# A chain of graph and dense layers on one core: inner activations of the first dense layer formed one chunk ahead of their outputs

## What was changed

* The gathered rows no longer have a place for each tile in `BIG` but a ring of 15 tiles (three chunks). From tile 15 on, GpSimd waits at the start of a chunk until the chunk three before it is transposed (`g0_tp`).
* Both transposes of a tile go to the two halves of bank 0, and the product over heads goes to `SW` (`HPROD`), so that bank 1 and `XS` are free.
* After the scores of chunk 0, VectorE forms the layer norm of chunk 0. TensorE transposes it after the projections of chunk 1 (`early_turn`), ScalarE copies it into the upper half of `HT2` (`early_xt`).
* The eight inner steps of chunk 0 (`early_hidden`) stand behind the projections of chunk 1 (step 0), chunk 2 (1, 2, 3), chunk 3 (4, 5, 6) and chunk 4 (7); their gelus stand on ScalarE behind `root("f0", c)` for c = 1, 2 and 3, ahead of the next Exp. Each step from the second on waits for the gelu of the one before.
* In the dense layer the order becomes inner steps of chunk 1 (with `select` between them), outputs of 0, inner steps of 2, outputs of 1, ..., inner steps of 4, outputs of 3, `slotsT`, outputs of 4. Inner activations alternate between two places of `BIG` (`act_at`).
* VectorE forms the layer norms of chunks 1 and 2 ahead of the selection, and those of 3 and 4 behind the outputs of 0 and 1. Roots, degrees and waits move by one chunk accordingly.

The diff, cut to its core:

```diff
-        FROM_ROW, FROM_COL = BIG[:, 0:NT * D], BIG[:, NT * D:2 * NT * D]
-        XTR = HT2[:, 0:KB * CW]
+        XTR, XT0 = HT2[:, 0:KB * CW], HT2[:, KB * CW:2 * KB * CW]
+        RAW = 3 * CH
+        HPROD = SW[:, 2 * CH * D - CH * D:2 * CH * D]
...
+        def from_row(t):
+            return BIG[:, t % RAW * D:(t % RAW + 1) * D]
+
+        def from_col(t):
+            return BIG[:, (RAW + t % RAW) * D:(RAW + t % RAW + 1) * D]
+
+        def early_bank(k):
+            return PB[(1, 7)[k % 2]]
+
+        def act_at(c):
+            at = 0 if c % 2 else 2 * RAW * D
+            return BIG[:, at:at + 8 * CW]
...
-                for buf, n in ((FROM_COL, t), (FROM_ROW, NT + t)):
-                    g.indirect_dma_start(out=buf[:, t * D:(t + 1) * D], out_offset=None, in_=a["x"],
+                if t >= RAW and t % CH == 0:
+                    g.wait_ge(sem("g0_tp"), t - RAW + CH)
+                for buf, n in ((from_col(t), t), (from_row(t), NT + t)):
+                    g.indirect_dma_start(out=buf, out_offset=None, in_=a["x"],
                                          in_offset=bass.IndirectOffsetOnAxis(ap=IDN[:, n:n + 1], axis=0)).then_inc(sem(f"g0_in{t // CH}"), 16)
...
-                        mm = pe.transpose(PB[k][:, b * P:(b + 1) * P], buf[:, t * D + b * P:t * D + (b + 1) * P], IDENT[:, :])
+                        mm = pe.transpose(PB[0][:, k * D + b * P:k * D + (b + 1) * P], buf[:, b * P:(b + 1) * P], IDENT[:, :])
...
+            def early_turn(j):
+                pe.wait_ge(sem("xs"), j + 1)
+                pe.wait_ge(sem("xt"), AHEAD + j + 1 - (1 if j == 0 else 2))
+                for b in range(KB):
+                    mm = pe.transpose(early_bank(j)[:, b * P:(b + 1) * P], XS[:, j * D + b * P:j * D + (b + 1) * P], IDENT[:, :])
+                mm.then_inc(sem("tp"), 1)
+
+            def early_hidden(h):
+                if h:
+                    pe.wait_ge(sem("f0_act"), h)
+                for s in range(2):
+                    for b in range(KB):
+                        mm = pe.matmul(early_bank(s)[:, 0:HALF], WA[:, b * 1024 + h * P:b * 1024 + (h + 1) * P],
+                                       XT0[:, b * CW + s * HALF:b * CW + (s + 1) * HALF], start=(b == 0), stop=(b == KB - 1))
+                mm.then_inc(sem("f0_hid"), 1)
+
             pe.wait_ge(sem("g0_weights"), 1)
             turn_pair(0)
-            for t in range(NT):
-                if (t + 1) % CH:
-                    turn_pair(t + 1)
-                project_pair(t)
-                if (t + 1) % CH == 0 and t + 1 < NT:
-                    turn_pair(t + 1)
+            for c in range(NC):
+                for j in range(CH):
+                    if j + 1 < CH:
+                        turn_pair(c * CH + j + 1)
+                    project_pair(c * CH + j)
+                if c == 1:
+                    for j in range(CH):
+                        early_turn(j)
+                    pe.wait_ge(sem("ld_f0"), 16 * 6)
+                    pe.wait_ge(sem("xt"), AHEAD + CH)
+                for h in ((), (0,), (1, 2, 3), (4, 5, 6), (7,))[c]:
+                    early_hidden(h)
+                if c + 1 < NC:
+                    turn_pair((c + 1) * CH)
...
-                    if c and h < 2:
-                        pe.wait_ge(sem(f"{st}_out"), (c - 1) * CH + (2, CH)[h])
+                    if c > 1 and h < 2:
+                        pe.wait_ge(sem(f"{st}_out"), (c - 2) * CH + (2, CH)[h])
...
                 def output(c, j):
+                    if c + 1 < NC and j in (0, 2):
+                        pe.wait_ge(sem(f"{st}_act"), (c + 1) * 8 + 7 + j // 2)
                     for h in range(8):
-                        mm = pe.matmul(f0_bank(j)[:, 0:D], HT[:, h * CW + j * P:h * CW + (j + 1) * P], WB[:, h * D:(h + 1) * D],
+                        mm = pe.matmul(f0_bank(j)[:, 0:D], act_at(c)[:, h * CW + j * P:h * CW + (j + 1) * P], WB[:, h * D:(h + 1) * D],
                                        start=(h == 0), stop=(h == 7))
                     mm.then_inc(sem(f"{st}_y"), 1)
 
+                pe.wait_ge(sem(f"{st}_act"), 8)
                 for j in range(CH):
-                    turn(st, 0, j, 0, 2)
-                pe.wait_ge(sem("ld_f0"), 16 * 6)
-                for c in range(NC):
+                    turn(st, 1, j, 0, 2)
+                for c in range(1, NC):
                     pe.wait_ge(sem("xt"), tiles_before(st) + AHEAD + c * CH + CH)
                     for h in range(8):
                         hidden(c, h)
-                        if c == 0:
+                        if c == 1:
                             select(h)
-                        if c == D_LAST + 1 and h == 0:
+                        if c == D_LAST + 2 and h == 0:
                             pe.wait_ge(sem("d_given"), 3)
                             pe.matmul(PB[7][:, 0:NT], PREV, BYNODE[:, 1:NT + 1], start=True, stop=False)
                             pe.matmul(PB[7][:, 0:NT], WRAP, BYNODE[:, 0:NT], start=False, stop=True)
                             pe.matmul(PB[7][:, 64:64 + NT], LAST, BYNODE[:, 1:NT + 1], start=True, stop=True).then_inc(sem("d_spread"), 1)
-                        if c == NC - 1 and h == 2:
-                            pe.wait_ge(sem("slot_rows"), 1)
-                            for k in range(4):
-                                pe.transpose(PB[0][:, k * P:(k + 1) * P], slot_srcf[:, k * P:(k + 1) * P], IDENT[:, :])
-                                pe.transpose(PB[7][:, k * P:(k + 1) * P], slot_dstf[:, k * P:(k + 1) * P], IDENT[:, :])
-                                mm = pe.matmul(PB[6][0:1, k * P:(k + 1) * P], SLF[:, 4 + k:5 + k], IDENT[:, :], start=True, stop=True)
-                            mm.then_inc(sem("slotsT"), 1)
-                    if c == 0:
+                    if c == 1:
                         select(8)
                     for j in range(CH):
                         if c + 1 < NC:
                             turn(st, c + 1, j, 0, 1)
-                        if j == 0:
-                            pe.wait_ge(sem(f"{st}_act"), c * 8 + 8)
-                        output(c, j)
+                        output(c - 1, j)
+                pe.wait_ge(sem("slot_rows"), 1)
+                for k in range(4):
+                    pe.transpose(PB[0][:, k * P:(k + 1) * P], slot_srcf[:, k * P:(k + 1) * P], IDENT[:, :])
+                    pe.transpose(PB[7][:, k * P:(k + 1) * P], slot_dstf[:, k * P:(k + 1) * P], IDENT[:, :])
+                    mm = pe.matmul(PB[6][0:1, k * P:(k + 1) * P], SLF[:, 4 + k:5 + k], IDENT[:, :], start=True, stop=True)
+                mm.then_inc(sem("slotsT"), 1)
+                for j in range(CH):
+                    pe.wait_ge(sem(f"{st}_out"), (NC - 2) * CH + j + 1)
+                    output(NC - 1, j)
...
+            def early_xt(j):
+                act.wait_ge(sem("tp"), AHEAD + j + 1)
+                act.activation(XT0.rearrange("p (b n) -> p b n", b=KB)[:, :, j * P:(j + 1) * P],
+                               early_bank(j)[:, 0:D].rearrange("p (b n) -> p b n", b=KB), ACT.Copy).then_inc(sem("xt"), 1)
+
+            def gelu(c, h, banks):
+                act.wait_ge(sem("f0_hid"), c * 8 + h + 1)
+                for s in range(2):
+                    ins = act.activation(act_at(c)[:, h * CW + s * HALF:h * CW + (s + 1) * HALF], banks[s][:, 0:HALF], ACT.Gelu_apprx_tanh, bias=B1[:, h:h + 1])
+                ins.then_inc(sem("f0_act"), 1)
...
+                if c == 0:
+                    for j in range(CH):
+                        early_xt(j)
+                for h in ((), (0, 1, 2), (3, 4, 5), (6, 7), ())[c]:
+                    gelu(0, h, (early_bank(0), early_bank(1)))
 
             st = "f0"
             act.wait_ge(sem("g0_mm"), NT)
             for j in range(CH):
-                to_xt(st, 0, j, 0, 2)
-            for c in range(NC):
+                to_xt(st, 1, j, 0, 2)
+            for c in range(1, NC):
                 for h in range(8):
-                    act.wait_ge(sem(f"{st}_hid"), c * 8 + h + 1)
-                    k = 2 + 2 * (h % 2)
-                    for s in range(2):
-                        ins = act.activation(HT[:, h * CW + s * HALF:h * CW + (s + 1) * HALF], PB[k + s][:, 0:HALF], ACT.Gelu_apprx_tanh, bias=B1[:, h:h + 1])
-                    ins.then_inc(sem(f"{st}_act"), 1)
-                    if h == 1 and c:
-                        root("g1", c - 1)
-                    if h == 4 and c == D_LAST + 1:
+                    gelu(c, h, (PB[2 + 2 * (h % 2)], PB[3 + 2 * (h % 2)]))
+                    if h == 3 and c > 1:
+                        root("g1", c - 2)
+                    if h == 5 and c == D_LAST + 2:
                         act.wait_ge(sem("deg"), 1)
                         act.activation(DINV[:, :], DINV[:, :], ACT.Sqrt).then_inc(sem("dinv"), 1)
                 if c + 1 < NC:
                     for j in range(CH):
                         to_xt(st, c + 1, j, 0, 1)
+            root("g1", NC - 2)
...
```

(32 more changed lines are left out.)

## The program it belongs to

```python
# graph layer 0 ("the head"): attention between heads of a node
xt = (layernorm(x) @ weight).reshape(-1, 4, 64)
alpha = softmax(leaky_relu(alpha_l(xt[row]) + alpha_r(xt[col]), 0.01), axis=1)
x = x + broadcast(einsum('nh,nhd->nd', alpha[:n], xt[col[:n]]))   # only the first n edges count
# dense layer 0: only the nodes with the largest weights are changed
n = layernorm(x); w = n @ wr + br
k = top half of the nodes by w, less one
x = n + x, and for the chosen nodes + w * (gelu(n @ w1 + b1) @ w2 + b2)     # 256 -> 1024 -> 256
# graph layer 1: x + gcn(layernorm(x)): needs the degree of each node and rows fetched by src
```

## Where the time went without the edit

| | |
|---|---|
| median of 3 runs | 2991.64 us (2990.69 to 2998.77) |
| profiled execution, its own time | 2972.67 us |
| its span, first to last instruction | 2970.9 us |
| mean granted TensorE clock | 0.835 of full speed |
| TensorE (matmul) busy | 2221.3 us, 75% |
| VectorE busy | 1685.0 us, 57% |
| ScalarE busy | 561.4 us, 19% |
| GpSimd (POOL) busy | 1308.6 us, 44% |

### Profiler output for the unedited kernel

The page is one execution under the profiler, slowest core; times in us unless marked ns, Lnnn a source line. Parts: engine busy times, 40 slices in busy tenths (PEclk is TensorE's granted clock), DMA queues, the critical chain, the costliest instruction groups (busy, mean ns, idle before and its releaser), DMA issues.

```text
span 2970.9 us, 35776 instructions
## 1 busy us (share of the span) xinstructions
PE 2221.3 (75%) x10798; PEld 1657.5 (56%) x10799; DVE 1685.0 (57%) x4705; ACT 561.4 (19%) x1128; POOL 1308.6 (44%) x1347
## 2 busy tenths in 40 slices
PE   1359964677777677915888888897788888887797
PEld 1347753444444453714666666675566666665576
DVE  2585423455555556735566666666467777766343
ACT  1332310011111111301222222231111111100232
POOL 7101125656665530066555565501666666762000
PEclk7669976788888888958899989998677777778899
DMA  6100032333333323164444444401333333331100
GB/s 188 39 4 25 26 89 80 92 84 99 98 98 91 93 67 106 41 197 131 124 122 120 121 128 120 120 17 59 92 89 89 89 88 91 89 90 32 41 13 22
DMA packets 118648, 252.64 MB, mean 85 GB/s; under 512 B 35571, under 2 KB 61549, under 8 KB 118494
## 3 DMA queue, kind: packets, MB, share of 16 engines
q0 software_dynamic: 70816, 206.43, 25.2%
q1 hardware_dynamic: 44462, 44.42, 4.7%
q10 hardware_dynamic: 3216, 0.01, 0.1%
HBM read 229.35 MB, written 21.43 MB: 84 GB/s over the span
## 4 chain that ended last, share of the span: by engine, by line
PE 48%; DVE 19%; another core or an unknown queue 14%; issue 12%; ACT 3%; DVEq 3%; DMA 1%; POOL 1%; SPq 0%; ACTq 0%
PE PB L997 7%; DVE ACC L1734 5%; PE PB L871 4%; PE PB L647 4%; PE PB L882 4%; PE PB L650 4%; PE PB L598 3%; PE PB L565 3%; PE PB L553 2%; PE PB L592 2%; PE PB L961 2%; PE PB L814 1%; PE PB L976 1%; DVE ACC L2219 1%
## 5 line engine op out<-in xcount | busy, mean ns | idle before, releaser
L463 POOL DMA_INDIRECT BIG<-table,SRCI x832 | 827.7, 995 | 696.1 <-DMA table<-ACC 231.8
L1734 DVE TENSOR_TENSOR ACC<-ACC,PB 128x256 f32 x832 | 348.5, 419 | 530.7 <-remote 247.0
L463 POOL DMA_INDIRECT BIG<-parts,SRCI x416 | 399.4, 960 | 456.4 <-DMA parts<-BIG 193.2
L997 PE MATMUL PB<-BIG,WA 128*128 128x264 f32 x832 | 359.6, 534 | 76.2 <-DVE BIG L2123 58.2
L647 PE MATMUL PB<-BIG,OH 128*128 128x256 f32 x832 | 273.7, 461 | 163.6 <-DVE ACC L1734 140.2
L650 PE MATMUL PB<-BIG,OH 128*128 128x256 bf16 x1248 | 186.9, 292 | 129.8 <-DVE ACC L1734 79.1
L647 PEld LDWEIGHTS PB<-BIG,OH 128*128 128x128 f32 x832 | 167.3, 223 | 200.4 <-DVE ACC L1734 132.7
L650 PEld LDWEIGHTS PB<-BIG,OH 128*128 128x128 bf16 x1248 | 123.6, 104 | 196.3 <-issue 109.4
L2219 DVE TENSOR_TENSOR ACC<-ACC,PB 128x264 f32 x416 | 176.4, 424 | 83.3 <-PE PB L997 37.8
L2123 DVE TENSOR_TENSOR BIG<-BIG 128x256 f32<-128x256 f32 x416 | 156.7, 417 | 105.8 <-ACT BIG L1275 91.7
L997 PEld LDWEIGHTS PB<-BIG,WA 128*128 128x128 f32 x832 | 166.8, 249 | 85.1 <-DVE ACC L2219 49.4
(11 more groups left out here) (467 smaller groups left out, 3287.1 us busy)
## 6 DMA issues: line engine op xcount, KB each, us to landing
BIG<-table,SRCI POOLq DMA_INDIRECT x832
BIG<-parts,SRCI POOLq DMA_INDIRECT x416
table<-ACC SPq DMA_DIRECT2D x10, 660.0 KB, 3.4
swtab<-HT SPq DMA_DIRECT2D x25, 256.0 KB, 2.0
BIG<-swtab SPq DMA_DIRECT2D x25, 256.0 KB, 4.3
parts<-BIG SPq DMA_DIRECT2D x5, 960.0 KB, 4.1
X<-in_x SPq DMA_DIRECT2D x1, 3072.0 KB
out<-X SPq DMA_DIRECT2D x4, 640.0 KB
```

The source lines that it names most:

```text
L463: g.indirect_dma_start(out=ring[:, k * width:(k + 1) * width], out_offset=None, in_=rows, in_offset=bass.IndirectOffsetOnAxis(ap=SRCI[:, n ...
L997: pe.matmul(PB[k % 4][:, 0:ROW], OH4[:, (q * GRP + k) * P:(q * GRP + k + 1) * P], G[:, (q * GRP + k) * ROW:(q * GRP + k + 1) * ROW], start ...
L1734: v.tensor_tensor(dst, dst, bank[:, k % 2 * D:(k % 2 + 1) * D], ALU.add).then_inc(sem(f"{st}_acc"), 1)
```

## Timing with the edit

The edit saved 1.6% of the run time.

The changed kernel takes 2951.16 us (median of 5 runs, 2950.6 to 2954.46), the kernel before 2995.98 in the same comparison (5 runs, 2990.69 to 3012.43): a ratio of 0.9843, 95% interval 0.982 to 0.9866, some 45 us. The forecast was 2958, 33 us less than the median shown then. The profiled spans differ by only 22.1 (2948.8 against 2970.9), and that has to be cleared up first.

What follows compares the result with a forecast made beforehand. It took the head to be bound by POOL's long gather runs and then an inter-engine chain, the dense layer by TensorE. 17.5 - 6 + 21.7 = 33.2 us off 2991.64 gave 2958, range 2932 to 2982.

Steps and rivals of the forecast that it cites:

- Chunk 0: Head: POOL's first run, cut to 30 gathers, releases results at 50.4; chunk 0 ends near 60, 43 us earlier.
- The third run: Head: POOL's 26 gathers from 77.5 to 110 hold chunk 2's first transposes to about 115; 17.5 of 43 us kept.
- the rule behind this step: Gather runs shorter than about 9 us do no harm; longer ones hold the chain, releasing 1.6 to 9.2 us after the run.
- third run harmless: Rival, head: the third run of gathers does not hold chunk 2; 54.6 us gained, 2937; chance 0.24.
- the ring gives nothing: Rival, head: results are late for another reason than POOL's run, chunk 0 still ends near 103; 2980; chance 0.13.
- the hold is no matter of POOL's pause: Rival, head: release at 99 as before, third run holds chunk 2 to about 157; 8.7 us slower, 3000; chance 0.08.
- The layer norm in the head: Head: chunk 0's layer norm, ten VectorE operations of 0.406 us or a little more, adds 4.1 us to the path.
- The inner steps in the head: Head: gelus between root and Exp cost 8.4 us in three chunks, taken as 6 net; bounds 0 and 20.
- the half clock: Rival, head: the early inner steps run at half clock, costing 20 us in place of 6; 2972; chance 0.09.
- The estimate of 12 us in the prediction: Head: by the skill page's figure, three more table loads in each of three chunks make the change about 12 us dearer.
- The dense layer: Dense layer: one 19.0 us window of inner steps and 2.7 us of idle time go, -21.7; bounds -13.5 and -24.
- The translation to the median: Whole kernel: the 33.2 us gain on a profiled execution of 2972.67 was taken off the median, 2991.64, giving 2958.

Runs made afterwards that it cites:

- two_ahead: Changed kernel, raw rows fetched once the chunk two before (not three) is transposed, destination gathers split behind chunks 3 and 4; ratio 0.9756 to the kernel before.
- dst_early: Changed kernel with the 16 gathers of destination rows moved from POOL's third run of gathers into the second; ratio 0.9824 to the kernel before.
- ring_only: Kernel before with only the waits of the gathers added: chunk c fetched once chunk c-3 is transposed; ratio 0.9904 to the kernel before.
- dst_split: Changed kernel with the 16 destination gathers out of the third run, eight waiting for chunk 2's transposes, eight for chunk 3's; ratio 0.9793 to the kernel before.
- spread_steps: two_ahead with chunk 0's gelus placed otherwise, at most two ahead of an Exp instead of three; ratio 0.9759 to the kernel before.
- paced1: spread_steps with one small index fill ahead of each of the first 32 gathers of each later graph layer; ratio 0.9762 to the kernel before.
- spaced: Changed kernel with three small index fills ahead of each of the third run's 16 destination gathers; ratio 0.9784 to the kernel before.

## Looking back

### Why the prediction was right, step by step

The direction and the place were right, the mechanism in the main, and the time lies in the range; the gain of the sum, 33.2, was 10 us too small against 43.5 up to the first gather.

*Chunk 0.* Release was set at 50.4 and came at 50.24; chunk 0's end at 60, and came at 58.12. That the release agrees to 0.2 us is luck: 5.1 us behind the run was the middle one of three readings, 4.2 was measured, and the run ended at 46.05, 0.8 later than the 45.28 that was taken. two_ahead moved the release of chunk 0 with the run, and dst_early that of chunk 1.

*The third run: the step that was mis-sized.* "They are held to about 115" took the hold for a closed door until the run is over. Chunk 2's first transposes came at 98.54, in the middle of the run. What the run did was to stretch VectorE's own chain (8.2 us from 87.90 to 96.08 instead of 2.1) and to hold two copies, until 105.80 and 112.97. The last release, 112.97, is near the 115, but two of the chunk's five tiles were through by then: chunk 1's root came 5.3 us behind it, where 9.9 lie between the first transposes and that root in the earlier trace rows (132.61 to 142.49). In the head, 24.2 us were left at chunk 1's root (142.49 to 118.27), with the layer norm already paid, where the sum had kept 17.5; these 6.7 are the larger part of the 10. The price of the hold is 38.90 - 21.35 = 17.6 in ring_only, which has no layer norm there, and 41.88 - 27.39 = 14.5 in the changed kernel against dst_split. Nor does the rule behind this step hold, that a run harms nothing for about 9 us and holds the chain from then on: the copies at 33.17 and 35.10 were in time after 25 us of a run, and the one at 99.69 after 23.6, between late ones. The rival "third run harmless" would have left about 39; "the ring gives nothing" and "the hold is no matter of POOL's pause" are refuted by ring_only and two_ahead.

*The layer norm in the head.* 4.1 was taken. VectorE's ten operations run from 80.14 to 83.53, 3.4 us. In the variants where chunk 2 is not held by the long run, the stretch is 26.28 to 27.39, which is 4.9 to 6.0 more than the 21.35 of before; the layer norm is 3.4 of that, the late wait of 1.2 to 1.3 in dst_split, dst_early and two_ahead is another part, and the rest is not taken apart. The difference to ring_only, 41.88 - 38.90 = 3.0, compares two held stretches and is no measure of it.

*The inner steps in the head.* From chunk 1's root to the next chunk's, 12.3 was computed; it took 130.49 - 118.27 = 12.22. Net 6 was taken for the three chunks; +5.77 was measured, and spread_steps gives it back by keeping two gelus ahead of an Exp where there were three. Of the eight steps, the half clock came only in step 0, for whose gelu ScalarE did not wait: it took 4.61 us (at 84.60) at a granted clock of 0.50. The other seven took 2.42 each, the three behind chunk 1's root at a granted clock of 1.00.

The Trainium skill (ScalarE: Activation LUTs, "What ACT_TABLE_LOAD costs") adds a drain of about 1.38 us to each load. The trace doesn't agree: the root ends at 118.48, the load starts at 118.49, takes 1.28, and the gelu behind it starts at 119.79, 0.02 us after its end. The estimate of 12 us in the prediction also counted three more loads in a chunk. It is one more, the gelu's: three loads from 118.49 to 129.19, where the kernel before has two, at 142.72 and 147.54. By the page's figure that is about 4 us in three chunks, an estimate.

*The dense layer.* -21.7 was taken; -23.57 was measured, near the bound of 24, and the stretch ahead of it gave another 1.50. VectorE's layer norms of chunks 3 and 4 cost nothing there: from the first output to the end of the last, TensorE waits three times for a gelu, 0.5 us each, and never for VectorE.

*The translation to the median.* The sum was taken off the median, 2991.64, and that was the right reference: the profiled execution of before was short in its later layers. The part that the change touches was not short, as far as one profile can tell: from chunk 4's root to the gather it took 218.07, and ring_only, with the same code there, 218.13.

### What to carry to other kernels

Look for a wait with a "remote" releaser that ends a few us after a long unbroken run of gathers ends: it may be the run that holds the hand-over, and not the producer. Break such a run where others are waiting for results, by a wait for a stage that is due anyway; two waits were worth 28.5 us here, and a better cut of the same gathers another 29. Work moved ahead of a function of another table set was free here as long as it ended before the next operand was there: two gelus were, three were not. And look for late waits in short runs as well; the length of a run alone did not tell where they begin.

### What the runs showed of the hardware

Gathers issued by POOL every 1.25 us make hand-overs between other engines late, by up to 32 us in the earlier trace rows; at 1.66 us (paced1) and at 2.6 us (spaced) they did not where I looked, and 22.68 us of POOL's own fills did not. Also an engine's wait for its own last result was late, by 1.35 and 1.21 us (89.60 and 93.16 above), and once by 7.27 (105.09). Not all hand-overs in a run are late, and the first late one came after 13.5 us in one run (89.60, from 76.09) and after more than 27 in another (35.10 still in time, from 7.80). The operations themselves took their usual time: a small one of VectorE 0.17, a copy of ScalarE 0.38. Of the Trainium skill's rule (SBUF — State Buffer, "Who interferes with whom") that a DMA never contends with a compute engine, the trace bears out only this last part: the operations are not slowed; what waits behind them goes on late. Which part of the chip delays it, no run here shows.
